# Attention on one core: value matmuls two steps behind the scores, transposed sums in the maxima's banks

## The edit

There are three probability buffers in place of two, and the value matmuls of a step come two steps behind its scores, at the second head of each step. The first self steps of a group therefore carry the last two cross steps of the group before. ScalarE copies the value sums a step later. The transposed sums go into the maxima's banks: TensorE fills and VectorE empties those banks in one fixed order of units and sums, counted by one pair of semaphores. The transposed maxima keep a place among the three score banks, with moved positions. GpSimd's masks of the second step come ahead of sending the cross rows.

```diff
+PROBS = 3
+LAG = 2
 BANKS = 3
+ROWS_STEP = {1: 1, 0: KS + 4}
 BANK_JOBS = []
 for _step in range(STEPS):
-    BANK_JOBS += [("score", _step * GH + h) for h in range(GH)]
-    BANK_JOBS += {0: [("rows", 1)], 1: [("sums", 1)], KS + 2: [("sums", 0)], KS + 4: [("rows", 0)]}.get(_step, [])
-assert len(BANK_JOBS) % BANKS == 1
+    for _h in range(GH):
+        BANK_JOBS.append(("score", _step * GH + _h))
+        if _h == 1:
+            BANK_JOBS += [("rows", _kind) for _kind in ROWS_STEP if ROWS_STEP[_kind] == _step]
 BANK_OF = {job: i % BANKS for i, job in enumerate(BANK_JOBS)}
-BANK_OF[BANK_JOBS[-1]] = 1
...
+SUMS_STEP = {1: 3, 0: KS + 3}
+
+
+def max_jobs(prev, nxt):
+
+    jobs = []
+    for step in range(STEPS):
+        jobs += [("sums", kind) for kind in SUMS_STEP if SUMS_STEP[kind] == step and (prev or not kind)]
+        if nxt:
+            jobs += [("unit", u) for u in units_of_step(step)]
+    return jobs
+
+
+FIRST_JOBS = [("unit", u) for u in range(UNITS)]
+ALL_JOBS = max_jobs(True, True)
+SINGLES = [j for j in ALL_JOBS if j == ("sums", 1) or j < ("unit", SELF_UNITS) and j[0] == "unit"]
+DOUBLES = [j for j in ALL_JOBS if j not in SINGLES]
+MAX_BANKS_OF = {j: (i % MAX_BANKS,) for i, j in enumerate(SINGLES)}
+MAX_BANKS_OF |= {j: (2, 3) if i % 2 == 0 else (0, 1) for i, j in enumerate(DOUBLES)}
+
+
+def jobs_before(n):
+
+    return len(FIRST_JOBS) + n * len(ALL_JOBS) - (0 if isinstance(n, int) and n == 0 else 1)
+
+
+def jobs_through(jobs, job, n):
+
+    return jobs_before(n) + jobs.index(job) + 1
+
+
+def job_freeing(jobs, job, n):
+
+    at = jobs.index(job)
+    back = next((d for d in range(1, at + 1) if set(MAX_BANKS_OF[jobs[at - d]]) & set(MAX_BANKS_OF[job])), None)
+    if back is None:
+        earlier = next(d for d in range(1, 9) if set(MAX_BANKS_OF[FIRST_JOBS[-d]]) & set(MAX_BANKS_OF[job]))
+        return jobs_before(n) - earlier + 1
+    return jobs_before(n) + at - back + 1
...
+        probs = [sb(f"probs{i}", [P, GH, T]) for i in range(PROBS)]
...
+        def max_bank(job):
+
+            first = MAX_BANKS_OF[job][0]
+            if len(MAX_BANKS_OF[job]) == 2:
+                return ps_max[first // 2]
+            return ps_max[first // 2][:, first % 2 * T:(first % 2 + 1) * T]
...
@@ GpSimd, one group @@
             def group(n, slot, k, prev, nxt):
+                jobs = max_jobs(prev, nxt)
                 reached_apart(pool, neg_split, n * 2 + 2, pool_passed)
                 mask_probs(n, 0)
+                mask_probs(n, 1)
                 send_rows(1, n, slot)
-                mask_probs(n, 1)
                 mask_probs(n, 2)
                 mask_probs(n, 3)
                 reached_apart(pool, masked, (n + 1) * KS * GH, pool_passed)
                 if prev:
-                    add_cross(n - 1)
+                    add_cross(n - 1, jobs_through(jobs, ("sums", 1), n))
                     reached_apart(pool, y_added, n, pool_passed)
                 if nxt:
-                    split_maxima(0, n + 1)
+                    split_maxima(0, n + 1, jobs_through(jobs, ("unit", SELF_UNITS - 1), n))
                     send_rows(0, n + 1, 1 - slot)
                     place_values(n + 1, 1 - slot, k + (slot == 1))
-                    split_maxima(1, n + 1)
+                    split_maxima(1, n + 1, jobs_through(jobs, ("unit", UNITS - 1), n))
...
@@ ScalarE, one group @@
-                    reached(act, summed, n * STEPS + step - 1)
+                    reached(act, summed, n * STEPS + step - PROBS + 1)
                     for h in range(GH):
                         g = (n * STEPS + step) * GH + h
                         act.wait_ge(scores_ready, g + 1)
-                        act.activation(probs[step % 2][:, h, off:T], bank(("score", step * GH + h))[:, off:T], ACT.Exp,
+                        act.activation(probs[step % PROBS][:, h, off:T], bank(("score", step * GH + h))[:, off:T], ACT.Exp,
                                        scale=SCALE)\
                            .then_inc(probs_ready, 1)
-                    if step == 0:
-                        copy_rows(1, n)
-                        if prev:
-                            copy_sums(1, n - 1)
-                    if step == KS:
+                        if h == 1 and step == ROWS_STEP[1]:
+                            copy_rows(1, n)
+                        if h == 1 and step == ROWS_STEP[0] and nxt:
+                            copy_rows(0, n + 1)
+                    if step == LAG - 1 and prev:
+                        copy_sums(1, n - 1)
+                    if step == KS + LAG - 1:
                         copy_sums(0, n)
-                    if step == KS + 4 and nxt:
-                        copy_rows(0, n + 1)
...
@@ VectorE, one group @@
-                for step in range(STEPS):
-                    if nxt:
-                        units(n + 1, units_of_step(step))
-                    if step == 1 and prev:
-                        normalise(1, n - 1)
-                    if step == KS + 2:
-                        normalise(0, n)
-
-            units(0, range(UNITS))
+                jobs = max_jobs(prev, nxt)
+                for job in jobs:
+                    ready = jobs_through(jobs, job, n)
+                    if job[0] == "unit":
+                        largest(job[1], ready)
+                    else:
+                        normalise(job[1], n - job[1], ready)
...
@@ TensorE, transposed sums and one group @@
-            def turn_sums(kind, n):
-                if kind and isinstance(n, int) and n == NG - 1:
-                    out = bank(("sums", kind))
-                else:
-                    out = take_bank(("sums", kind), n + 1 if kind else n)
+            def turn_sums(kind, n, free):
+                out = max_bank(("sums", kind))
                 pe.wait_ge(sums_copied, n * 2 + kind + 1)
+                reached(pe, max_done, free)
                 for t in range(QT):
                     ins = pe.transpose(out[:, t * P:(t + 1) * P], sums[kind][:, t * P:(t + 1) * P], ident[:, :])
-                ins.then_inc(sums_turned, 1)
+                ins.then_inc(max_ready, 1)
 
             def group(n, slot, k, prev, nxt):
+                jobs = max_jobs(prev, nxt)
+
+                def fill(u, *chunks):
+                    unit(u, 1 - slot, job_freeing(jobs, ("unit", u), n), *chunks)
+
                 for step in range(STEPS):
                     if step == 0:
                         pe.wait_ge(shift_self[slot], k * 16 * LANES)
                         if nxt:
                             pe.wait_ge(self_loaded[1 - slot], (k + (slot == 1)) * LOAD_A)
-                    if step == 1:
+                    if step == LAG:
                         pe.wait_ge(values_ready, n + 1)
                     if step == KS:
                         pe.wait_ge(shift_cross[slot], k * 16 * LANES)
                         if nxt:
                             pe.wait_ge(cross_loaded[1 - slot], (k + (slot == 1)) * LOAD_B)
-
+                    for kind in SUMS_STEP:
+                        if SUMS_STEP[kind] == step and (prev or not kind):
+                            turn_sums(kind, n - kind, job_freeing(jobs, ("sums", kind), n))
 
                     for h in range(GH):
                         scores(n, step, h, slot)
                         if nxt and step < KS:
-                            unit(n + 1, units_of_step(step)[h], 1 - slot)
+                            fill(units_of_step(step)[h])
                         elif nxt:
-                            unit(n + 1, units_of_step(step)[h // 2], 1 - slot, (h % 2,))
-
-                        if step and h == (GH - 1 if step <= KS else 1):
-                            weigh(n, step - 1, slot)
-                        elif not step and h == 1 and prev:
-                            weigh(n - 1, STEPS - 1, 1 - slot)
-                    if step == 0:
-                        turn_rows(1, n)
-                    elif step == KS + 4 and nxt:
-                        turn_rows(0, n + 1)
-                    if step == 1 and prev:
-                        turn_sums(1, n - 1)
-                    if step == KS + 2:
-                        turn_sums(0, n)
+                            fill(units_of_step(step)[h // 2], (h % 2,))
+
+                        if h == 1:
+                            if step == ROWS_STEP[1]:
+                                turn_rows(1, n)
+                            if step == ROWS_STEP[0] and nxt:
+                                turn_rows(0, n + 1)
+                            if step >= LAG:
+                                weigh(n, step - LAG, slot)
+                            elif prev:
+                                weigh(n - 1, STEPS - LAG + step, 1 - slot)
...
@@ TensorE, behind the last group @@
-            weigh(NG - 1, STEPS - 1, (NG - 1) % 2)
-            turn_sums(1, NG - 1)
+            for step in range(STEPS - LAG, STEPS):
+                weigh(NG - 1, step, (NG - 1) % 2)
```

(82 more changed lines are left out.)

## The computation

```python
def attention(x, cross_input):
    q, k, v = heads(x @ Wq + bq), heads(x @ Wk + bk), heads(x @ Wv + bv)
    att = where(causal, einsum('bhqd,bhkd->bhqk', q, k) * scale, -inf)
    y = einsum('bhqk,bhkd->bhqd', softmax(att), v)
    qc, kc, vc = heads(x @ Wcq + bcq), heads(cross_input @ Wck + bck), heads(cross_input @ Wcv + bcv)
    attc = einsum('bhqd,bhkd->bhqk', qc, kc) * scale
    y = y + einsum('bhqk,bhkd->bhqd', softmax(attc), vc)
    return joined(y) @ Wp + bp
x = x + attention(layernorm(x), ctx)
x = x + experts(layernorm(x))      # 8 experts, the best 2 of each row, GELU(gate0) * gate1
```

## The kernel as it stood

| what | before |
|---|---|
| median of 3 runs | 1057.5 us (1056.92 to 1060.51) |
| the profiled execution, its own time | 1055.7 us |
| its span in the trace | 1054.0 us |
| busy: PE, PEld | 925.5 us (88%), 484.4 us (46%) |
| busy: DVE, ACT, POOL | 620.2, 473.2, 277.7 us (59, 45, 26%) |
| mean granted TensorE clock | 0.907 of full speed |
| from 380 to 460 us, in the attention: PE, DVE, ACT busy | 74.47, 64.74, 57.63 of 80 us |

### One profiled run, no edit

The page is one execution under the profiler, slowest core; times in us unless marked ns, Lnnn a source line. Parts: engine busy times, 40 slices in busy tenths (PEclk is TensorE's granted clock), DMA queues, the critical chain, the costliest instruction groups (busy, mean ns, idle before and its releaser), DMA issues. The chain is left out here.

```text
span 1054.0 us, 19810 instructions
## 1 busy us (share of the span) xinstructions
PE 925.5 (88%) x5163; PEld 484.4 (46%) x5164; DVE 620.2 (59%) x997; ACT 473.2 (45%) x990; POOL 277.7 (26%) x496
## 2 busy tenths in 40 slices
PE   5998399999999999999999999877737999999994
PEld 3554243444344433444344433316734565556652
DVE  5763388778877888777877788004681323233231
ACT  2332017676766777766767677533101111111110
POOL 3000411232122311222122311203002554545551
PEclk9999559999999999999999999758556999999997
DMA  6998531653346424463244423005200222222221
GB/s 209 348 363 251 199 67 31 132 112 57 91 95 130 95 54 92 110 131 82 57 104 110 114 54 104 1 1 165 100 1 21 40 45 45 45 45 41 49 40 21
DMA packets 58635, 101.46 MB, mean 96 GB/s; under 512 B 11856, under 2 KB 33104, under 8 KB 57584
## 3 DMA queue, kind: packets, MB, share of 16 engines
q1 hardware_dynamic: 48848, 90.09, 31.8%
q0 software_dynamic: 9760, 11.05, 6.6%
HBM read 63.72 MB, written 36.83 MB: 95 GB/s over the span
## 5 line engine op out<-in xcount | busy, mean ns | idle before, releaser
L686 DVE TENSOR_REDUCE neg_max<-ps_max 128x1 f32<-128x1024 f32 (+4 forms) x512 | 417.0, 852 | 96.6 <-PE ps_max L740 50.4
L662 ACT ACTIVATE probs<-ps_bank 128x512 f32<-128x512 f32 (+3 forms) x768 | 366.5, 547 | 189.3 <-PE ps_bank L771 102.2
L771 PE MATMUL ps_bank<-q_cross,k_cross 50*128 50x512 f32 x512 | 198.4, 465 | 17.2 <-ACT probs L662 14.5
L740 PE MATMUL ps_max<-k_cross,q_cross 48*128 48x512 f32 x512 | 200.3, 472 | 2.4 <-DVE neg_max L686 2.4
L787 PE MATMUL ps_sum<-probs,values 128*32 128x512 f32 (+3 forms) x1536 | 195.3, 582 | 7.0 <-ACT sums L652 6.3
L771 PEld LDWEIGHTS ps_bank<-q_cross,k_cross 50*128 50x128 f32 x512 | 86.1, 190 | 170.5 <-ACT probs L662 128.5
L1445 PE MATMUL ps_gate<-w_gate,xT_e 128*128 x312 | 150.1, 604 | 1.1 <-ACT xT_e L1402 1.1
L728 PE MATMUL ps_max<-k_self,q_self 48*128 48x128 f32 (+3 forms) x256 | 92.7, 425 | 18.7 <-POOL mask_q L562 18.5
L1405 ACT ACTIVATE gelu<-ps_gate 128x512 f32<-128x512 f32 x39 | 23.3, 598 | 181.8 <-PE ps_gate L1445 181.8
L767 PE MATMUL ps_bank<-q_self,k_self 50*128 50x512 f32 (+3 forms) x256 | 86.9, 395 | 13.6 <-ACT probs L662 9.9
L740 PEld LDWEIGHTS ps_max<-k_cross,q_cross 48*128 48x128 f32 x512 | 85.7, 191 | 17.7 <-DVE neg_max L686 16.5
(11 more groups left out here) (197 smaller groups left out, 935.8 us busy)
## 6 DMA issues: line engine op xcount, KB each, us to landing
k_cross<-scr_kc SPq DMA_DIRECT2D x96, 128.0 KB, 4.4
scr_kc<-parts SPq DMA_DIRECT2D x16, 512.0 KB, 5.7
w_gate<-in_gating_w SPq DMA_DIRECT2D x8, 1024.0 KB, 8.7
scr_v<-v_out SPq DMA_DIRECT2D x12, 512.0 KB, 5.0
q_self<-scr_q SPq DMA_DIRECT2D x96, 64.0 KB, 2.6
k_self<-scr_k SPq DMA_DIRECT2D x96, 64.0 KB, 2.3
q_cross<-scr_qc SPq DMA_DIRECT2D x96, 64.0 KB, 2.2
values_in<-scr_v SPq DMA_DIRECT2D x16, 384.0 KB, 6.1
```

The lines of the kernel that those rows point to most:

```text
L662: act.activation(probs[step % 2][:, h, off:T], bank(("score", step * GH + h))[:, off:T], ACT.Exp, scale=SCALE)\
L686: dve.tensor_reduce(neg_max[kind][:, h * QT + t:h * QT + t + 1], scores, AX.X, ALU.max, negate=True).then_inc(unit_max, 1)
L740: ins = pe.matmul(ps_max[u % 2][:, c * T:(c + 1) * T], q, rounded(k_cross[slot][rows, h % LH, c * T:(c + 1) * T]), start=True, stop=True)
L771: ins = pe.matmul(out[:, :], rounded(k_cross[slot][rows, h % LH, off:off + P]), rounded(q_cross[slot][rows, h % LH, :]), start=True, stop= ...
```

## Expected

The prediction took VectorE to bound the cross steps at 2.4 us; 2.2 + 0.5 + 0.3 = 3.0 us a group, times 15 is 45 us, plus some 4 us in the last group, gave 1008 us, between 985 and 1034 us.

## Timing with the edit

New time over old: 1.1006, so slower.

The changed kernel took 1165.26 us (median of 4 runs, 1160.02 to 1170.84) against 1058.89 us before: a ratio of 1.1006, 95% interval 1.0942 to 1.1071. Its profiled execution took 1170.84 us. The mean granted clock fell from 0.907 to 0.808.

A forecast was written before the change was run, and what follows sets the result against it.

The forecast's parts named there:

- That loop is cut; VectorE becomes the limit at 2.4 us: Attention's cross steps: value matmuls no longer wait for exponentials; step falls from 2.67 us, saving 2.2 us a group.
- 0.5 us a group from the sums: VectorE's reciprocals in the attention: transposed sums no longer hold a score bank, so 0.5 us a group of waiting is gained.
- The self steps give little: Self steps of each group: lose a 0.69 us TensorE wait, take on about 0.4 us of longer value matmuls; gain 0.3 us.
- The 4 us forecast for the last group: Last attention group, without maxima: steps fall toward ScalarE's 2.07 us, some 4 us more gained.
- The way to the slower side that was named: Self steps lengthen 1 to 1.5 us a group, TensorE's order delays VectorE in cross steps: about 1075 us; slower given 0.04.

## Review

### Why the prediction was wrong

The prediction added up gains only: a shorter cross step, the place of the sums and a little in the self steps, 3.0 us a group and 49 us in all, at full clock. The step that failed first is what it put at nothing, without a reason: TensorE's wait for the shifted maxima's rows at a group's first cross step, and the clock behind it. The main cause is two lines of GpSimd's program that the prediction did not speak of. The change let GpSimd mask the second self step ahead of sending the shifted cross rows; they were sent 7.24 us behind a group's first self score in place of 5.07 us, TensorE stood idle for them at the first cross step (34.6 us in all, 0.3 before), and the granted clock then fell to half for 10 to 20 us, in group after group. With those two lines alone put back in the changed kernel it took 1064.32 us in place of 1165.26, at a clock of 1.00 in the attention; with that order alone in the kernel before, 1132.76 us in place of 1059.17.

**Most of the loss is the clock, not the wait.** The two profiled executions lie 115.1 us apart (spans of 1169.1 and 1054.0 us). 34.6 us of that were TensorE's waiting; the other 80.5 us are mostly work at half clock: the same 5163 matmuls were busy for 1017.4 us in place of 925.5, and the cross step with the self maxima's transposes took 4.39 us and not 3.10. That the idle time brings these falls about is shown by filling it: with 28 transposes of a constant ahead of the wait, and the rows still sent behind the mask, the clock from 300 to 620 us stayed at 0.98 to 1.00, and a group less those transposes took 33.88 us, about what it took before the change (33.81). With 14 of them all four executions (1115.15 to 1138.07 us) were faster than any of the changed kernel (1160.02 to 1170.84), with work added. The Trainium skill's "TensorE: Matmul & The Clock Gate", under "HAM oscillation — how this bites in real kernels", describes a matmul loop whose waits for DMAs send the clock to half, so that the next tile starts slow; the trace agrees with it in that, with TensorE busy for 0.92 of 2 us and the clock at 0.56 in the next 2 us. The idle time is not the whole of it: the clock also fell without such a wait, in one group of four with 14 transposes and, for short whiles, in the kernel before (0.50 from 528 to 530 us).

**"That loop is cut; VectorE becomes the limit at 2.4 us": failed.** The forecast was that value matmuls two steps behind no longer wait for the exponentials of the scores right ahead of them, so that a cross step falls from 2.67 us to VectorE's 2.4. That loop was cut, but another, nearly as long, stood behind it. Between two sets of value matmuls stand four scores, and there are three score banks, so the fourth has to wait until ScalarE has read the first: value matmuls 1.0 us (480.32 to 481.32), the first score reaching ScalarE 0.53 (481.85), its exponential and the way back to TensorE 0.65 (the fourth score at 482.50, behind a wait of 0.40 us for ScalarE), 0.43 to the next value matmuls (482.93). That is 2.61 us, and of the 0.27 us forecast for a step 0.06 came. With the rows in time and the value matmuls of six steps cut to half the columns, the step was 2.27 us and VectorE ran without a break: they are in the loop, and VectorE's limit lies below it, and below the 2.4 us of the forecast.

**"0.5 us a group from the sums": the wait went, the gain did not.** The forecast was that VectorE no longer waits for transposed sums held up by the score banks. Its wait ahead of its reciprocals fell from 10.7 us in 19 to 0.2 us in 16. But with the rows sent in time, the step that holds the self sums' transposes took 3.75 us (value matmuls at 516.65 and 520.40) against 3.10 us before (505.68 to 508.78). The sums now take banks of the maxima, and TensorE's next matmul for a maximum waits 0.34 us until VectorE has emptied another. Before the change, then with the rows in time:

```profile
505.68 1.07 PE L787 MATMUL ps_sum<-probs,values 128*32 128x512 f32 x8
...
508.78 1.06 PE L787 MATMUL ps_sum<-probs,values 128*32 128x512 f32 x8
...
516.65 1.06 PE L830 MATMUL ps_sum<-probs,values 128*32 128x512 f32 x8 [0.27 <-ACT sums L700]
...
519.74 0.50 PE L787 MATMUL ps_max<-k_cross,q_cross 48*128 48x512 f32 x1 [0.34 <-DVE neg_max L733]
...
520.40 1.07 PE L830 MATMUL ps_sum<-probs,values 128*32 128x512 f32 x8
```

**"The self steps give little": right.** They took 11.86 us before (487.94 to 499.80) and 11.75 us with the rows sent in time (499.37 to 511.12), 0.11 us less where 0.3 were forecast. The 4 us forecast for the last group, which computes no maxima, did not come: it ran at half clock, and a cross step took 4.07 us before (690.81 to 694.88) and with the rows in time (699.71 to 703.78).

So even without the late rows the forecast of 1008 us would have failed: 1064.32 against 1059.17 us, ratio 1.0041 (1.0003 to 1.0080). From one sending of the rows to the next, groups took 33.4 to 33.9 us at full clock before, and 34.7 to 34.8 us in four of 14 with a short fall of the clock; with the rows in time all 14 took 34.0 to 34.6 us at full clock. Where 3.0 us a group were to be gained, some 0.7 us were lost (medians of 33.5 and 34.3 us), and that the clock no longer fell hides a part of it in the total. The way to the slower side that was named, longer self steps and VectorE held back, 1075 us, was not the one that came. The sum was made from engine times at full clock, and no line of it asked whether a transfer that was just in time before would still be so.

### What to carry to other kernels

Before a reordering is priced, follow every transfer that the critical engine waits for, even one with hardly a wait in the profile before (0.3 us in all): here the rows had some 0.6 us to spare (the second of two transfers issued at about 493.6, 5.5 to 5.6 us to land, wanted at 499.80), the change sent them 2.17 us later in the group (7.24 less 5.07), and two lines on an engine that is busy for 26% of the span cost 10%. Where the granted clock moves, an idle microsecond on TensorE is to be priced with what follows at half clock. And when a change cuts the loop that sets a step, look for the next loop (here bank reuse) before taking the busiest engine's time for the new step.

### What the runs showed of the hardware

- The clock's fall outlasts its cause by far: behind 1.10 us of waiting it stood at 0.50 (1.2 of 2.4 GHz) for some 20 us, with TensorE busy for 2.00 of 2 us in most stretches.
- Less work can be slower: with the rows in time and half of the value matmuls' columns in six steps the kernel took 1133.61 us (one execution) against 1064.32, as the clock lay at 0.50 for long stretches, though TensorE never waited over 0.75 us for the rows from 190 to 640 us. With 14 transposes ahead of the late rows it fell in one group of four with the wait filled. What exactly lets it fall is not settled by these runs.
- An 8 KB transfer of rows took 1.9 us to land (median) for the self rows, sent in the changed kernel at 516.74 with a DMA share of 0.02, and 5.6 (before) to 6.4 us (changed) for the cross rows, which are sent while the next group's loads are under way (492.35, DMA share 1.06). The Trainium skill's "DMA: Bandwidth & Descriptors", under "Queues, rings and completion order", says that each DMA engine takes turns between the queues that have work for it; the landing times fit that, and no run here tests it alone. The landing times before, then in the changed kernel (count, KB each, median us to landing):

```profile
q_self<-shift_rows POOLq DMA_DIRECT2D x32, 8.0 KB, 1.9
q_cross<-shift_rows POOLq DMA_DIRECT2D x32, 8.0 KB, 5.6
...
q_cross<-shift_rows POOLq DMA_DIRECT2D x32, 8.0 KB, 6.4
```
